# Late expert tiles of a mixture-of-experts block, written out without a loop and with one table read for each tile

## The chip, the cores and the metric

The kernel runs on one core of a Trainium2 chip. It is one program for the core's five instruction streams: TensorE (PE, matmuls), VectorE (DVE), ScalarE (ACT), GpSimd (POOL) and SyncE (SP, here only DMA issue). They run beside each other and meet at semaphores. The metric is the device time of one execution in microseconds, the median over several runs.

## The reference: what is computed

A batch of 4 sequences of 1024 tokens with 128 features passes two residual blocks. The first is a causal similarity gate; the second, which the change touches, sends each token to one of eight experts:

```python
x = x + ga * attn(layernorm(x) * (1 + ca) + sa)
h = layernorm(x) * (1 + cb) + sb
top1 = argmax(softmax(h @ router_W + router_b))         # one of 8 experts a token
y = relu(h @ W1[top1] + b1[top1]) @ W2[top1] + b2[top1] # 128 -> 512 -> 128, all float32
x = x + gb * prob[top1] * y
```

## The kernel before

In the first part (until about 157 us) the program works through eight halves of 512 tokens: layer norms, the similarities of the first block, and the router. POOL scatters each finished token row (388 floats) into a DRAM tensor `expert_rows`, grouped by expert. Afterwards the rows are worked off in tiles of 128 rows that all belong to one expert. There can be at most 39 of them (TILES). The first eight (EARLY) come from a first table, which is ready after half of the tokens; the other 31, tiles 8 to 38, come from the final table. The tables lie in SBUF: `tile_exp` holds the expert of each tile, `tile_row` the first row of its data.

Since the expert is known only at run time, an engine reads the number from the table into a register and uses it as an offset: ACT into W1 (L637), DVE into the biases b1 and b2 (L912, L918), PE into W2 (L1193). SP reads `tile_row` and uses it as the address of the load. Such a read is the instruction TENSOR_LOAD. `window` (L293 in the profile) reads eight neighbouring values at once; the tables are laid out in windows of eight values that start every six tiles, because one step works on three tiles at a time.

The three engines run in steps. In step s, `tile_step` does on each engine its part of three tiles:

- PE transposes tile s (L1178), multiplies tile s-1 by W1 (four products, L1185, eight passes in the trace), and multiplies tile s-2 by W2 (four products, L1193, eight passes).
- ACT copies the W1 of tile s's expert (L637) and the transposed tile (L639), then applies Relu to tile s-1 (L644).
- DVE adds b1 to tile s-1 (L912), then finishes tile s-2: b2, the token numbers, the gate, the residual (L918, L920, L922, L924).

An engine's stream is in order, so a step's instructions come out in this order on each. Six buffers `tb` hold loaded tiles; SP loads tile n when tile n-6 is finished (L354, waits for `t_fin`). POOL sends finished tiles out by an indirect DMA (L521). Between stages two buffers alternate.

Steps 0 to 7 are written out. Steps 8 to 37 are a loop of five iterations of six steps in the instruction stream of PE, ACT and DVE (`late_steps`, L308): a read of eight values at its head, six steps, an addition and a branch at its end. Steps 38 to 40 follow it, after one more read of eight. SP and POOL have loops of their own over the same tiles.

Of the kernel before, what the change touches and what calls it, by code (L numbers as in the profile page):

```python
# [38 lines left out]
E, F = 8, 512  # L39
FC = F // P  # L40
TOKENS = B * T
TILES = (TOKENS + E * (P - 1)) // P
REGION = TOKENS + P
# [7 lines left out]
SLOTS = 6  # L51
WINDOWS, WINDOW = TILES // SLOTS + 1, SLOTS + 2


EARLY = (TOKENS // 2 - E * (P - 1)) // P
# [14 lines left out]
def build(nc, x_d, ema_d, decay_d, tau_d, blend_d, seq_d, rw_d, rb_d, w1_d, b1_d, w2_d, b2_d, c_d, wmod_d, out_d):  # L70
    ctx = ExitStack()
    with ctx:
        def sb(name, shape, dt=f32):
            return ctx.enter_context(nc.sbuf_tensor(name, shape, dt))
# [64 lines left out]
        on = sb("on", [P, NT, D])  # L139
# [42 lines left out]
        tile_exp = sb("tile_exp", [1, WINDOWS * WINDOW], i32)  # L182
        tile_row = sb("tile_row", [1, WINDOWS * WINDOW], i32)
# [68 lines left out]
        def half(buf, u):  # L252

            a = H * (u % 2)
            return buf[:, a:a + H, :] if len(buf.shape) == 3 else buf[:, a:a + H]

        def half_x(u):
            return x_d[u // 2][T // 2 * (u % 2):T // 2 * (u % 2 + 1)].rearrange("(t p) d -> p t d", p=P)
# [29 lines left out]
        def window(eng, table, i):  # L288

            at = table[0:1, i * WINDOW:i * WINDOW + WINDOW] if isinstance(i, int) else \  # L290
                table[0:1, bass.ds(i * WINDOW, WINDOW)]
            top = E - 1 if table is tile_exp else E * REGION + (DUMMY - 1) * P
            _, values = nc.values_load_multi_w_load_instructions(  # L293
                at, engines=[eng.engine], min_val=0, max_val=top,
                skip_runtime_bounds_check_because="the table is made on chip within these bounds whatever the counts are")
            return values

        def early_steps(eng, step):


            eng.wait_ge(S["table0_d"], 1)
            first = window(eng, tile_exp, 0)
            return lambda s: step((s - 2) // SLOTS, (s - 2) % SLOTS, lambda d: first[s - d])

        def late_steps(eng, step):

            eng.wait_ge(S["table_d"], 1)
            with eng.Fori(1, (TILES - 3) // SLOTS) as i:  # L308
                now = window(eng, tile_exp, i)
                for j in range(SLOTS):  # L310
                    step(i, j, lambda d: now[2 + j - d])
            last = window(eng, tile_exp, (TILES - 3) // SLOTS)
            for j in range(3):
                step((TILES - 3) // SLOTS, j, lambda d: last[2 + j - d])

        def lives(i, j, d):

# [3 lines left out]
        @block.sync  # L321
        def _(sp):
            sp.dma_start(c4[:, :], c_d).then_inc(S["ld_c"], 16)

            def load_xa(u):
                if u >= 2:
                    sp.wait_ge(S["xn1_d"], u - 1)
                sp.dma_start(half(xa, u), half_x(u)).then_inc(ld_xa[u % 2], 16)

            def load_xr(u):  # L330
                if u >= 2:
                    sp.wait_ge(S["x1_d"], u - 1)
                sp.dma_start(half(xr, u), half_x(u)).then_inc(ld_xr[u % 2], 16)

            load_xa(0)
            sp.dma_start(wmod[:, :], wmod_d).then_inc(S["ld_wmod"], 16)
            load_xa(1)
            load_xr(0)
            load_xr(1)
            sp.wait_ge(S["consts"], CONSTS)  # L340
            sp.dma_start(rows_d[E * REGION:E * REGION + DUMMY * P, :].rearrange("(j p) c -> p j c", p=P),
                         pad_row[:, :].unsqueeze(1).to_broadcast([P, DUMMY, ROW])).then_inc(S["dummy_out"], 16)
            load_xa(2)
            load_xa(3)
            for u in range(2, HALVES):
                if u + 2 < HALVES:
                    load_xa(u + 2)
                load_xr(u)

            def load(i, slot, at):  # L350

                if not isinstance(i, int) or i > 0:
                    sp.wait_ge(S["t_fin"], (i - 1) * SLOTS + slot + 1)
                sp.dma_start(tb[slot][:, :], rows_d[bass.ds(at[slot], P), :]).then_inc(loaded[slot], 16)  # L354


            sp.wait_ge(S["table0_d"], 1)
            at = window(sp, tile_row, 0)
            for u in range(HALVES // 2):
                sp.wait_ge(rows_out[u % RING], 16 * H)  # L360
            for slot in range(SLOTS):
                load(0, slot, at)

            sp.wait_ge(S["pad_at_d"], 1)
            _, pads = nc.values_load_multi_w_load_instructions(
                pad_at[0:1, :], engines=[sp.engine], min_val=0, max_val=E * REGION - P,
                skip_runtime_bounds_check_because="an expert has at most all tokens")
            for e in range(E):
                sp.dma_start(rows_d[bass.ds(pads[e], P), :], pad_row[:, :]).then_inc(S["pads_out"], 16)
            for slot in range(EARLY - SLOTS):  # L370
                load(1, slot, at[SLOTS:])
            sp.wait_ge(S["table_d"], 1)
            at = window(sp, tile_row, 1)
            for n, q in enumerate(rows_out):
                sp.wait_ge(q, 16 * H * len(range(n, HALVES, RING)))
            sp.wait_ge(S["pads_out"], 16 * E)
            sp.wait_ge(S["dummy_out"], 16)

            for slot in range(EARLY - SLOTS, SLOTS):
                load(1, slot, at)  # L380
            with sp.Fori(2, TILES // SLOTS) as i:
                at = window(sp, tile_row, i)
                for slot in range(SLOTS):
                    load(i, slot, at)
            at = window(sp, tile_row, TILES // SLOTS)
            for slot in range(TILES % SLOTS):
                load(TILES // SLOTS, slot, at)
            for slot in range(SLOTS):
                sp.wait_ge(stored[slot], 16 * ((TILES - 1 - slot) // SLOTS + 1))

        @block.gpsimd
        def _(pool):
# [121 lines left out]
            def put(i, j, _):  # L514

                if not lives(i, j, 2):
                    return
                n, slot, rnd = tile_at(i, j, 2)
                pool.wait_ge(S["t_fin"], n + 1)
                pool.sem_inc(S["put_turn"], 1)  # L520
                pool.indirect_dma_start(out_rows, bass.IndirectOffsetOnAxis(ap=tok[slot][:, :], axis=0),  # L521
                                        ob[slot][:, :], None, bounds_check=last_row, oob_is_err=False)\
                    .then_inc(stored[slot], 16)
            for n in range(SLOTS):
                put(0, n, None)
            with pool.Fori(1, (TILES - 3) // SLOTS) as i:
                for j in range(SLOTS):
                    put(i, j, None)
            for j in range(3):
# [3 lines left out]
        def _(act):  # L533
# [124 lines left out]
            for m in range(-1, HALVES):  # L658
# [26 lines left out]
                if m == HALVES - 1:  # L685
                    act.wait_ge(S["ld_w1"], 16)
                    early = early_steps(act, tile_step)
                    early(0)
# [14 lines left out]
            for n in range(2, EARLY):  # L703
                early(n)
            late_steps(act, tile_step)

        @block.vector
        def _(dve):
# [298 lines left out]
            dve.wait_ge(S["ld_b"], 16)  # L1007
            dve.wait_ge(S["b1_ok"], 1)
            early = early_steps(dve, tile_step)
            early(0)  # L1010
            router_at(HALVES - 1, place)
# [52 lines left out]
        def _(pe):  # L1064
# [131 lines left out]
            for m in range(-1, HALVES):  # L1196
                run_at(m, sims)
                if m == HALVES - 2:
                    pe.wait_ge(S["pl_d"], 2)
                    pe.wait_ge(S["hots_d"], 2)  # L1200
                    pe.matmul(p_count, ones_h[:, :], hot_sum[:, :], start=True, stop=True).then_inc(S["cnt0_d"], 1)
                run_at(m, ema_sims)
                router_at(m, router)
                if m < HALVES - 1:
                    run_at(m, lambda _: keep_warm(WARM[m % 2]))
                else:

                    pe.wait_ge(S["mx_d"], H * HALVES)
                    pe.wait_ge(S["fam_d"], HALVES)
                    pe.wait_ge(S["onT_d"], HALVES)  # L1210
                    pe.wait_ge(S["ld_w1"], 16)
                    pe.wait_ge(S["ld_w2"], 16)
                    early = early_steps(pe, tile_step)
                    early(0)
                run_at(m + 1, turn_on)
                run_at(m - 1, turn_h2)
                router_at(m, rank)
# [34 lines left out]
```

## Time and profile before

| | us |
|---|---|
| median of 3 runs | 254.26 |
| lowest and highest | 253.42 and 256.72 |
| span of the profiled execution | 250.5 |

| engine | busy us | share of the span |
|---|---|---|
| PE | 188.2 | 75% |
| PE weight load | 139.2 | 56% |
| DVE | 177.1 | 71% |
| ACT | 137.1 | 55% |
| POOL | 137.5 | 55% |

How to read this: busy time counts only instructions that compute or that POOL spends on a DMA. A read of a table into a register, a branch and a wait are not busy time. They appear under the engine's queue, with a q behind its name (PEldq is PE's). "Issue" as the cause of idle time says that the engine waited for nothing that the profile shows. Matmuls are pipelined: the next starts before the last has ended, so the time from start to start tells more than the length of one.

### The profile page before, as it was taken

How to read it: one execution, taken by the hardware profiler on the slowest of the kernel's cores; microseconds unless marked ns; L12 is line 12 of the kernel's file. 1: busy time of each engine (PE TensorE's matmuls, PEld its weight loads, DVE VectorE, ACT ScalarE, POOL GpSimd, SP SyncE). 2: the span in 40 equal slices, each digit the busy share in tenths (PEclk: the TensorE clock that was granted, in tenths of full speed). 3: DMA queues.
4: the chain of work that ended last, by engine and by line, in shares of the span. 5: the costliest groups of instructions: out<-in, count | busy, mean ns of one | idle time of the engine just before them, and what ended most of it. 6: DMA issues, size and time to landing. Idle time of an engine off the chain costs nothing.

```text
span 250.5 us, 4660 instructions
## 1 busy us (share of the span) xinstructions
PE 188.2 (75%) x1113; PEld 139.2 (56%) x1114; DVE 177.1 (71%) x610; ACT 137.1 (55%) x386; POOL 137.5 (55%) x155
## 2 busy tenths in 40 slices
PE   1790469869898498989775345989989898989940
PEld 0140244435456254556444334878989898989930
DVE  3640336998899969798999374987878787878750
ACT  2320848576767586857482182266656565656610
POOL 8330433565747489886847757735363535353540
PEclk9999999995999959965999575599999999999995
DMA  5979711111202021221104913694343435353200
GB/s 151 304 242 330 225 43 43 42 43 44 78 7 82 4 97 42 104 66 63 66 32 150 294 54 128 235 306 138 122 132 113 136 99 143 110 153 97 65 2 0
DMA packets 22729, 28.72 MB, mean 115 GB/s; under 512 B 3210, under 2 KB 18352, under 8 KB 22712
## 3 DMA queue, kind: packets, MB, share of 16 engines
q1 hardware_dynamic: 16280, 15.32, 20.6%
q0 software_dynamic: 3296, 8.46, 9.4%
q10 hardware_dynamic: 3136, 4.75, 6.2%
q8 instruction: 6, 0.10, 0.2%
q14 instruction: 11, 0.09, 0.1%
HBM read 17.08 MB, written 11.89 MB: 116 GB/s over the span
## 4 chain that ended last, share of the span: by engine, by line
PE 36%; DVE 18%; ACT 13%; POOL 12%; issue 11%; ACTq 5%; DMA 2%; POOLq 1%; DVEq 0%; SPq 0%
PE banks L1193 13%; PE banks L1185 13%; ACT xn L547 5%; ACTq L657 4%; POOL expert_rows L484 4%; PE banks L1134 4%; ACT junk L583 3%; DVE rows L793 3%; POOL rstd L442 2%; PE banks L1178 2%; POOL h L458 2%; DVE mx L773 2%; POOL rows L462 2%; DMA wmod<-in_L_wmod 2%; ACT mods L564 1%
## 5 line engine op out<-in xcount | busy, mean ns | idle before, releaser
L521 POOL DMA_INDIRECT out_x<-ob,tok x39 | 38.3, 982 | 42.8 <-DVE ob L924 41.0
L1134 PE MATMUL banks<-onT 128*128 128x512 f32 (+3 forms) x96 | 44.8, 602 | 5.8 <-DVE mx L773 3.8
L1185 PE MATMUL banks<-h2s,w1s 128*128 128x128 f32 x312 | 44.2, 288 | 0.0
L1193 PE MATMUL banks<-w,hid 128*128 x312 | 42.5, 280 | 1.9 <-ACT hid L644 1.9
L484 POOL DMA_INDIRECT expert_rows<-rows,pos x32 | 33.7, 1052 | 13.7 <-issue 7.9
L644 ACT ACTIVATE hid<-hidb 128x512 f32<-128x512 f32 x39 | 24.6, 630 | 30.3 <-DVE hidb L912 30.2
L1185 PEld LDWEIGHTS banks<-h2s,w1s 128*128 128x128 f32 x312 | 40.4, 202 | 0.3
L1193 PEld LDWEIGHTS banks<-w,hid 128*128 128x128 f32 x312 | 38.7, 195 | 2.4 <-issue 2.3
L912 DVE TENSOR_TENSOR hidb<-banks,b 128x512 f32<-128x512 f32 x39 | 26.9, 691 | 8.1 <-PE banks L1185 6.4
L1134 PEld LDWEIGHTS banks<-onT 128*128 128x128 f32 x96 | 18.7, 227 | 20.3 <-issue 11.0
L773 DVE TENSOR_REDUCE mx<-banks 128x1 f32<-128x128 f32 (+7 forms) x32 | 24.0, 751 | 6.3 <-PE banks L1136 5.9
L474 POOL TENSOR_TENSOR og<-out,mods 128x512 f32<-128x512 f32 x8 | 10.1, 1268 | 28.4 <-DVE out L758 15.8
L637 ACT ACTIVATE w1s<-w 128x512 f32 x39 | 24.0, 616 | 2.9 <-issue 2.9
L442 POOL TENSOR_TENSOR rstd<-var,minus_half 128x4 f32<-128x4 f32 x16 | 16.3, 1019 | 9.9 <-DVE var L728 9.1
L1077 PE MATMUL banks<-mod,pick 4*128 4x256 f32 (+1 forms) x16 | 11.7, 880 | 9.5 <-ACT mods L564 7.9
L1178 PE MATMUL banks<-ident,tb 128*128 128x128 f32 x39 | 11.6, 299 | 8.3 <-DMA tb<-expert_rows 4.2
L918 DVE TENSOR_TENSOR y<-banks,b 128x128 f32<-128x128 f32 x39 | 11.4, 291 | 9.0 <-PE banks L1193 9.0
L1102 PE MATMUL banks<-ones_h 128*128 128x512 bf16 x66 | 17.5, 416 | 0.0
L547 ACT ACTIVATE xn<-xa,nbias,rstd 128x128 f32<-128x128 f32 x32 | 13.1, 478 | 6.5 <-DVE nbias L738 6.5
L599 ACT ACTIVATE on<-out,rn 128x128 f32<-128x128 f32 x32 | 10.2, 390 | 9.9 <-POOL rn L442 9.9
L547 ACT ACTIVATE xn<-rows,nbias,rstd 128x128 f32<-128x128 f32 x32 | 13.1, 481 | 4.6 <-DVE nbias L806 4.6
L1108 PE MATMUL banks<-ident,on 128*128 128x128 f32 x32 | 6.1, 323 | 11.0 <-ACT on L599 11.0
(173 smaller groups left out, 332.5 us busy)
## 6 DMA issues: line engine op xcount, KB each, us to landing
tb<-expert_rows SPq DMA_DIRECT2D x39, 194.0 KB, 2.4
xa<-in_L_attn_x SPq DMA_DIRECT2D x8, 256.0 KB, 2.7
xr<-in_L_attn_x SPq DMA_DIRECT2D x8, 256.0 KB, 2.7
w<-in_L_ffn_W ACTq DMA_DIRECT2D x1, 2048.0 KB, 9.2
expert_rows<-pad_row SPq DMA_DIRECT2D x8, 194.0 KB, 3.9
expert_rows<-pad_row SPq DMA_DIRECT2D x1, 1358.0 KB, 7.1
out_x<-ob,tok POOLq DMA_INDIRECT x39, 2.3
b<-in_L_ffn_b ACTq DMA_DIRECT2D x1, 512.0 KB, 16.1
```

The lines of the kernel that those rows point to most:

```text
L442: pool.tensor_tensor(out, in_, minus_half[:, 0:in_.shape[1]], ALU.pow).then_inc(done, 1)
L484: pool.indirect_dma_start(rows_d[:, :], bass.IndirectOffsetOnAxis(ap=pos_ring[group_of(u)[0] % 3][:, at:at + 1], axis=0), rows_ring[u % RI ...
L521: pool.indirect_dma_start(out_rows, bass.IndirectOffsetOnAxis(ap=tok[slot][:, :], axis=0), ob[slot][:, :], None, bounds_check=last_row, oo ...
L547: ins = act.activation(out[:, at, :], src(t), ACT.Identity, bias=nbias[:, at:at + 1], scale=rstd[:, at:at + 1])
L637: act.activation(w1s[slot % 2][:, :], w1[:, bass.ds(expert(0) * F, F)], ACT.Copy).then_inc(S["t_w1s"], 1)
L644: act.activation(hid[slot % 2][:, :], hidb[slot % 2][:, :], ACT.Relu).then_inc(S["t_hidr"], 1)
L773: dve.tensor_reduce(mx[:, at:at + 1], p_sim[t % 2][:, 0:(at + 1) * P], AX.X, ALU.max).then_inc(S["mx_d"], 1)
L912: dve.tensor_tensor(hidb[slot % 2][:, :].rearrange("p (c n) -> p c n", c=FC), p_hid[slot % 2].rearrange("p (c n) -> p c n", c=FC), bias, A ...
L1102: pe.matmul(p_on, ones_h[:, :], ones_h[:, :].unsqueeze(1).to_broadcast([P, H, P]), start=True, stop=True)
L1134: ins = pe.matmul(p_sim[t % 2][:, c:c + w], mine, onT[:, c:c + w], start=True, stop=not last)
L1185: ins = pe.matmul(p_hid[slot % 2][:, c * P:(c + 1) * P], w1s[slot % 2][:, c * P:(c + 1) * P], h2s[slot % 2][:, :], start=True, stop=True)
L1193: ins = pe.matmul(p_y[slot % 2], hid[slot % 2][:, c * P:(c + 1) * P], w2[:, bass.ds(expert(2) * (FC * D) + c * D, D)], start=(c == 0), sto ...
```

## The change

The late steps are written out. In place of `window`, a new function `tile_value` reads one value; each engine reads three values before the first late step and then, after step s, the value of tile s+1. A read whose value an engine never uses is dropped when the program is built: ACT needs only the tile of the present step, so it makes one read at the start and not three. SP reads one address before each load, and POOL's loop is written out with no reads in it.

```diff
+        def tile_value(eng, table, n):
+
+            i = max(0, n // SLOTS if n >= EARLY else 0)
+            at = i * WINDOW + n - i * SLOTS
+            _, values = nc.values_load_multi_w_load_instructions(
+                table[0:1, at:at + 1], engines=[eng.engine], min_val=0, max_val=E - 1 if table is tile_exp else E * REGION,
+                skip_runtime_bounds_check_because="the table is made on chip within these bounds whatever the counts are")
+            return values[0]
...
             eng.wait_ge(S["table_d"], 1)
-            with eng.Fori(1, (TILES - 3) // SLOTS) as i:
-                now = window(eng, tile_exp, i)
-                for j in range(SLOTS):
-                    step(i, j, lambda d: now[2 + j - d])
-            last = window(eng, tile_exp, (TILES - 3) // SLOTS)
-            for j in range(3):
-                step((TILES - 3) // SLOTS, j, lambda d: last[2 + j - d])
+            ahead = {n: tile_value(eng, tile_exp, n) for n in range(EARLY - 2, EARLY + 1)}
+            for s in range(EARLY, TILES + 2):
+                step((s - 2) // SLOTS, (s - 2) % SLOTS, lambda d: ahead[s - d])
+                ahead.pop(s - 2)
+                if s + 1 < TILES:
+                    ahead[s + 1] = tile_value(eng, tile_exp, s + 1)
...
-            with sp.Fori(2, TILES // SLOTS) as i:
-                at = window(sp, tile_row, i)
-                for slot in range(SLOTS):
-                    load(i, slot, at)
-            at = window(sp, tile_row, TILES // SLOTS)
-            for slot in range(TILES % SLOTS):
-                load(TILES // SLOTS, slot, at)
+            for n in range(2 * SLOTS, TILES):
+                load(n // SLOTS, n % SLOTS, {n % SLOTS: tile_value(sp, tile_row, n)})
...
-            with pool.Fori(1, (TILES - 3) // SLOTS) as i:
+            for i in range(1, (TILES - 3) // SLOTS):
```

The order of instructions on PE at the start of the late steps, before the change (ISA and REGISTER_ALU rows are register operations; `loaded2` is the arrival of tile 8, in the third buffer):

```order
L1193 MATMUL banks<-w,hid 128x128
L308 UNCONDITIONAL_BRANCH [waits table_d]
L308 ISA
L293 TENSOR_LOAD tile_exp
L1176 ISA
L67 ISA [waits loaded2]
L1178 MATMUL banks<-ident,tb 128x128 [waits t_h2s]
L1181 REGISTER_ALU
L1185 MATMUL banks<-h2s,w1s 128x128 [waits t_hidb,t_h2s,t_w1s]
```

The same place on PE after the change, up to the end of step 8 and the start of step 9 (the lines are three higher, so that L1181, L1188 and L1196 are the former L1178, L1185 and L1193):

```order
L302 TENSOR_LOAD tile_exp [waits table_d]
L302 TENSOR_LOAD tile_exp x2
L1181 MATMUL banks<-ident,tb 128x128 [waits t_h2s,loaded2]
L1188 MATMUL banks<-h2s,w1s 128x128 [waits t_hidb,t_h2s,t_w1s]
L1188 MATMUL banks<-h2s,w1s 128x128 x3
L1196 ISA [waits t_y1,t_hidr]
...
L1196 MATMUL banks<-w,hid 128x128
L302 TENSOR_LOAD tile_exp
L1181 MATMUL banks<-ident,tb 128x128 [waits t_h2s,loaded3]
```

The head with its branch is gone, and a TENSOR_LOAD stands between the last matmul of a step and the transpose of the next, at the end of each of the steps 8 to 37.

DVE between two steps inside the loop, before:

```order
L922 TENSOR_TENSOR y<-y,tb 128x128 [waits t_y1]
L924 TENSOR_TENSOR ob<-y,tb 128x128 [waits t_y2]
L909 REGISTER_ALU
L912 ISA [waits t_hidr,t_hid]
L912 TENSOR_TENSOR hidb<-banks,b 128x512
```

And after (L925, L927 and L915 are the former L922, L924 and L912):

```order
L925 TENSOR_TENSOR y<-y,tb 128x128 [waits t_y1]
L927 TENSOR_TENSOR ob<-y,tb 128x128 [waits t_y2]
L302 TENSOR_LOAD tile_exp
L915 ISA [waits t_hidr,t_hid]
L915 TENSOR_TENSOR hidb<-banks,b 128x512
```

A TENSOR_LOAD has taken the place of the register addition, between the last work on one tile and the first on the next.

## Rows read from the trace of the kernel before

**Rows 1.** The page, chain of work that ended last, shares by engine.
```profile
PE 36%; DVE 18%; ACT 13%; POOL 12%; issue 11%; ACTq 5%; DMA 2%; POOLq 1%; DVEq 0%; SPq 0%
```

**Rows 2.** Timeline of PE at the loop's exit: start us, length us, instructions [idle before].
```profile
231.22 0.27 PE L1178 MATMUL banks<-ident,tb 128*128 128x128 f32 x1
...
232.22 1.06 PE L1193 MATMUL banks<-w,hid 128*128 x8
233.12 0.27 PE L1178 MATMUL banks<-ident,tb 128*128 128x128 f32 x1
...
234.12 1.06 PE L1193 MATMUL banks<-w,hid 128*128 x8
235.60 0.30 PE L1178 MATMUL banks<-ident,tb 128*128 128x128 f32 x1 [0.42 <-issue]
...
236.70 0.39 PE L1193 MATMUL banks<-w,hid 128*128 x2
```

**Rows 3.** Busy time by loop iteration: start:end, length, engines' busy us, PE clock, DMA.
```profile
173.31:185.84 12.53, 11.76 (x102) 11.50 (x103) 9.89 (x32) 8.12 (x19) 6.19 (x7) 1.00 0.45 138
...
210.90:223.44 12.54, 11.75 (x103) 11.50 (x103) 9.61 (x30) 8.00 (x18) 5.91 (x7) 1.00 0.45 128
```

**Rows 4.** Waits from 173 to 236: total us, times, longest us.
```profile
SPq L354 <- DVE ob L924: 38.8, 28, 1.8
...
ACT hid L644 <- DVE hidb L912: 20.8, 31, 1.2
...
PE banks L1178 <- issue: 4.0, 6, 0.8
```

**Rows 5.** Timeline of DVE at the loop's exit.
```profile
234.08 0.29 DVE L924 TENSOR_TENSOR ob<-y,tb 128x128 f32<-128x128 f32 x1
234.43 0.69 DVE L912 TENSOR_TENSOR hidb<-banks,b 128x512 f32<-128x512 f32 x1
235.33 0.29 DVE L918 TENSOR_TENSOR y<-banks,b 128x128 f32<-128x128 f32 x1 [0.21 <-PE banks L1193]
...
235.98 0.29 DVE L924 TENSOR_TENSOR ob<-y,tb 128x128 f32<-128x128 f32 x1
237.01 0.69 DVE L912 TENSOR_TENSOR hidb<-banks,b 128x512 f32<-128x512 f32 x1 [0.73 <-PE banks L1185]
```

**Rows 6.** Timeline of PE at the loop's entry.
```profile
170.77 0.27 PE L1178 MATMUL banks<-ident,tb 128*128 128x128 f32 x1
...
173.31 0.33 PE L1178 MATMUL banks<-ident,tb 128*128 128x128 f32 x1 [0.47 <-issue]
...
175.40 0.27 PE L1178 MATMUL banks<-ident,tb 128*128 128x128 f32 x1
```

**Rows 7.** Line L293, table reads 160 to 236, entry, exit: ns min/median/max, starts.
```profile
L293 SPq TENSOR_LOAD <-tile_row x6: 522/530/533, 166.9 to 224.4; - x6
L293 PEldq TENSOR_LOAD <-tile_exp x6: 591/600/749, 172.3 to 234.7; - x6
L293 ACTq TENSOR_LOAD <-tile_exp x6: 546/552/563, 173.0 to 235.3; - x6
L293 DVEq TENSOR_LOAD <-tile_exp x5: 602/718/749, 173.8 to 223.8; - x5
...
L293 PEldq TENSOR_LOAD <-tile_exp x1: 742/742/742, 172.3 to 172.3; - x1
...
L293 PEldq TENSOR_LOAD <-tile_exp x1: 749/749/749, 234.7 to 234.7; - x1
...
L293 DVEq TENSOR_LOAD <-tile_exp x1: 605/605/605, 236.2 to 236.2; - x1
```

**Rows 8.** Line L308, loop instructions of PE at the exit: ns min/median/max, starts.
```profile
L308 PEldq ALU_OP  x1: 32/32/32, 234.5 to 234.5; - x1
L308 PEldq COMPARE_BRANCH  x1: 83/83/83, 234.5 to 234.5; - x1
```

**Rows 9.** Busy time and PE clock (after the five engines) of two earlier stretches.
```profile
118.30:138.80 20.50, 13.78 (x76) 8.57 (x76) 19.15 (x67) 10.03 (x34) 14.47 (x14) 1.00 0.26 90
138.80:145.60 6.80, 3.90 (x20) 3.25 (x21) 1.88 (x14) 2.20 (x8) 3.86 (x4) 0.50 0.73 238
```

**Rows 10.** Timeline of PE around 139 us.
```profile
139.44 0.47 PE L1178 MATMUL banks<-ident,tb 128*128 128x128 f32 x1 [4.24 <-DMA tb<-expert_rows]
```

## The prediction

> **What bounds the kernel now.** I read the chain of work that ended last first. PE holds the largest share of it, 36% [rows 1], but that is a mean over two different halves. The change touches only the second half, the expert tiles from tile 8 on, so I read that stretch by itself: PE in order of time [rows 2], then busy time by loop iteration [rows 3], then the waits [rows 4].
>
> Inside a loop iteration PE runs its tiles without a gap. One step's transpose (L1178) starts at 231.22 and the next at 233.12, so a step takes 1.90 us, and no idle time stands beside those rows [rows 2]. The engines around it have room: over the whole stretch ACT waited 20.8 us for DVE, and SP 38.8 us for finished tiles [rows 4]. POOL, which sends the results out, is busy 5.9 us of an iteration's 12.53 [rows 3]. DVE looks less loaded than it is. Its step goes L912 at 234.43, L918 at 235.33, L924 at 235.98 [rows 5], that is 0.90 + 0.65, and from L924 at 234.08 to L912 at 234.43 another 0.35: again 1.90. So DVE has hardly any slack beside PE.
>
> At the loop's edges this breaks. An iteration of six steps should take 6 x 1.90 = 11.37 us (1.895 each, more exactly) but takes 12.53 [rows 3]: 1.16 us are lost at each of four back edges. The engine sat idle for "issue", which names no other engine: 4.0 us in six places [rows 4]. The entry into the loop costs 0.83: L1178 goes from 170.77 over 173.31 to 175.40 where two steps should give 3.80 and 4.63 passed [rows 6]. The exit costs 0.68: L1193 runs from 234.12 to 236.70, 2.58 for a step of 1.90 [rows 2].
>
> **What the change removes.** Four back edges, one entry, one exit: 4 x 1.16 + 0.83 + 0.68 = 6.15 us. That is the most it can win, as every load of the table would have to be free. The update of registers between matmuls (L1181 and the like) goes too; I cost it at nothing, because PE issues it while its array still works, and step after step shows no idle time [rows 2]. POOL's loop and its branch vanish as well; POOL idles about half of each iteration, so nothing there. The same holds for SP.
>
> **What it adds.** PE and DVE get three reads of a table value in a row before the first late tile, and then one read at the end of each of 30 steps; before they made one read in six steps. ACT gets 31, SP 27. So what does one read cost on the path? The trace holds this operation, with eight values each: on PE 600 ns at the median, on DVE 718, on ACT 552, on SP 530 [rows 7]. The best sample is the loop's exit, where a read follows a step and nothing is fetched from elsewhere by a taken branch. PE's read took 749 ns and started at 234.7, while the step's L1193 matmuls ran until 235.2 (234.12 and 1.06); that head start of 0.5 us did not hide it. PE stood idle 0.42 us and the step came to 2.58 us [rows 2, 7]. At the entry too a read of 742 ns that was issued early left the engine waiting [rows 6, 7], whereas those at the back edges, issued after the branch, took about 600. I take from this that a PE read ends about half a microsecond after the last matmul is issued, however early it stands in the queue. The addition and the branch that stand before the exit's read, 83 ns at least for the branch [rows 8], therefore buy back next to nothing when they go. PE's step with a read: 2.58, at best some 0.05 less.
>
> DVE has no cover for its read at all, because its own step was full. At the exit L924 started at 235.98, the 605 ns read at 236.2, and L912 at 237.01: 1.03 in place of 0.35 [rows 5, 7]. Its step is then 0.90 + 0.65 + 1.03 = 2.58, less about 0.1 for the addition and the branch, 2.48; with the 718 ns of the other reads it is 2.6. So PE and DVE come out alike, near 2.5 to 2.6, and they wait side by side, not one after the other: the read on DVE starts as PE works on the matmuls that L912 needs. Behind the read on PE stand the transpose and the matmuls of the next step; behind DVE's stands L912, and behind that ACT's Relu (L644) and PE's L1193. ACT has 20.8 us of waiting over 31 tiles, 0.67 each, against a read of 0.55, and a longer step gives it more [rows 4, 7]. SP reads before it waits for a finished tile, and it waits 1.4 us each time (38.8 over 28), so 0.53 is hidden [rows 4, 7]. If those covers were gone, each would add its own 0.5 at most in place of PE's, not on top.
>
> The unknown is that the new read brings one value and not eight. No row has a read of one value. Above, it can cost what eight cost. Below, the bound is nothing: a register addition on PE costs no visible time. The rows say little on how the time splits, but the four engines read the same eight values in 530 to 718 ns, which looks like a way to memory and back rather than a cost by value. I take 0.05 to 0.1 off for seven values less: a step of 2.50 us.
>
> The Trainium skill, page "DMA: Bandwidth & Descriptors", section on latency and other measured facts, gives a tensor_load a floor of about 600 ns and says that the compiler unrolls to spread it. By that floor a step would be 2.55 and the sum 1.5 us higher. The rows above agree on 600 for eight values; none shows one value.
>
> The sum: 30 steps x (2.50 - 1.90) = +18.0. The first three reads: the entry's 0.83, less 0.2 for four register operations of the loop's head (32 ns each as an addition has [rows 8], with about as much between), plus two reads of 0.6 and the issue between = +1.95. Removed: -6.15. Together **+13.8 us**. The profiled execution's span of 250.5 becomes 264.3. The median of the three runs, 254.26, is 3.8 above that span; with the same 3.8 the forecast is **268.0 us**, 5.4% slower.
>
> **The rivals.** *The read of one value is short or hidden, and the loop's end wins.* Then a step stays at 1.90 and all of the 6.15 comes in, 248 us. It decides at the point where 30 steps and the start add 6.15: a step longer by less than (6.15 - 1) / 30 = 0.17 us. For this PE would have to run its read under the half microsecond of matmuls that it has already issued, and DVE, which hides nothing, would have to read in about 0.15 us. For it speaks that no row has one value; against it the exit, where an early start on PE saved nothing. 6 in 100. The Trainium skill, page "Runtime: NRT & Kernel Launch", section on instruction fetch, holds that a taken branch can break the prefetch of instructions and that full unrolling is preferred where possible. That rule points this way; the rows bear it out for a part only: a back edge cost 1.16 and the exit without a taken branch 0.68, so 0.48 is the branch's and the rest is there in straight code too.
>
> *A read of half length.* If most of the 0.6 goes by value, a read takes about 0.3, a step 2.2: 30 x 0.3 + 1.4 - 6.15 = +4.2, so 258.5. 9 in 100.
>
> *PE's clock falls.* With 1.96 us of busy time (11.75 over six steps [rows 3]) in 2.50, PE would be busy 78% and idle at every step; now it is at 94%. The clock stood at full level, 2.4 GHz, through 118.3 to 138.8 with PE busy 13.78 of 20.50 us, 67%, and at half, 1.2 GHz, for the 6.8 us after 138.8 [rows 9], when PE had stood idle for 4.24 us before 139.44 [rows 10]. The gaps here would be 0.6, which speaks against. If it happens, the passes of a tile take twice their time, 1.8 us more: in 6.8 us 1.6 tiles get done and not 2.7, a loss of 2.8 us each time. Three such stretches give 276. 10 in 100.
>
> *The change doesn't reach the path*, as reads are made where the engines wait anyway, and it comes out within 2% by another sum, such as a read of 0.25: 254 to 259. 5 in 100, beside a part of the half-length case.
>
> **How the numbers follow.** My forecast with steps of 2.4 to 2.65 has 70 in 100, and gives +10.8 to +18.3, 265 to 272.5. The range takes in the upper part of the half-length case and the first clock stretches: 260 to 276. About 2% is what a measurement of this kernel can tell from no change, so the bounds are 249.2 and 259.3. Faster: the short read, 0.06. Same: the last rival and half of the half-length case, 0.09. Slower: 0.85.
>
> **What would show it.** In the changed kernel's profile the loads of the table should stand 33 times on PE's queue in the late part, each about 0.55 to 0.75 us; L1178 should follow L1178 at 2.5 us with an idle time of about 0.4 for "issue" at each of 30 steps, none larger at every sixth; DVE's L924 to L912 should be 0.9 to 1.0. If single reads last 0.2 or PE shows no gap, the price of a read is wrong. If the step is well above 2.6, something waits in turn that I took as side by side, or the clock fell.

## The result, and the profile after

| | before | changed |
|---|---|---|
| median of 18 runs each, us | 253.47 | 252.05 |
| lowest and highest, us | 252.05 and 256.72 | 250.7 and 255.6 |
| span of the profiled execution, us | 250.5 | 250.4 |

The ratio of changed to before is 0.993, with a 95% interval from 0.990 to 0.996: 0.7% faster, which is 1.8 us. A few executions of either kernel fall into a slower state; the ratio leaves them out, the medians in the table, which are 1.4 us apart, do not. The gain is clear of the noise, but it lies well within the 2% that the prediction counted as "same", and its direction is opposite to that of the forecast of 268.0 us, whose range began at 260.

The two spans are nearly equal because the part ahead of the late tiles, which the change doesn't touch, took 1.66 us longer in the profiled execution of the changed kernel. I therefore measure the late part by itself, from the transpose of step 7 to that of step 38: 64.83 us before (170.77 to 235.60, the ends are in [rows 6] and [rows 2]) and 63.19 after (172.43 to 235.63). The difference, 1.64 (from unrounded times), lies between the 1.4 and the 1.8 above.

The table reads of the changed kernel (ns min/median/max, first and last start); they answer to [rows 7]:

```profile
L302 PEldq TENSOR_LOAD <-tile_exp x33: 296/306/453, 173.7 to 235.0; - x33
L302 DVEq TENSOR_LOAD <-tile_exp x33: 299/305/370, 175.3 to 236.6; - x33
L302 ACTq TENSOR_LOAD <-tile_exp x31: 274/277/296, 174.5 to 235.7; - x31
L302 SPq TENSOR_LOAD <-tile_row x27: 269/279/283, 176.1 to 228.9; - x27
```

The counts are as forecast. The length is not: one value takes 0.30 us on PE and DVE, where eight took 0.60 and 0.72.

PE at the start of the late steps, which answers to [rows 6], and then two later steps:

```profile
172.43 0.27 PE L1181 MATMUL banks<-ident,tb 128*128 128x128 f32 x1
...
175.00 0.30 PE L1181 MATMUL banks<-ident,tb 128*128 128x128 f32 x1 [0.50 <-issue]
...
176.98 0.27 PE L1181 MATMUL banks<-ident,tb 128*128 128x128 f32 x1
```

```profile
181.00 0.27 PE L1181 MATMUL banks<-ident,tb 128*128 128x128 f32 x1
181.11 1.06 PE L1188 MATMUL banks<-h2s,w1s 128*128 128x128 f32 x8
182.07 1.16 PE L1196 MATMUL banks<-w,hid 128*128 x8
183.06 0.27 PE L1181 MATMUL banks<-ident,tb 128*128 128x128 f32 x1
183.17 1.06 PE L1188 MATMUL banks<-h2s,w1s 128*128 128x128 f32 x8
184.07 0.52 PE L1196 MATMUL banks<-w,hid 128*128 x3
```

The transposes follow the W2 products at once (0.99 us from L1196 at 182.07 to L1181 at 183.06, against 0.90 in [rows 2], but L1196 itself lasts 1.16 here and not 1.06), though a read stands between them. No idle time is listed. What is late is the start of L1196: 0.96 us after L1188, not 0.89. On DVE in the same stretch:

```profile
180.58 0.69 DVE L915 TENSOR_TENSOR hidb<-banks,b 128x512 f32<-128x512 f32 x1 [0.26 <-PE banks L1188]
181.31 0.29 DVE L921 TENSOR_TENSOR y<-banks,b 128x128 f32<-128x128 f32 x1
...
181.96 0.29 DVE L927 TENSOR_TENSOR ob<-y,tb 128x128 f32<-128x128 f32 x1
182.50 0.69 DVE L915 TENSOR_TENSOR hidb<-banks,b 128x512 f32<-128x512 f32 x1 [0.24 <-issue]
183.37 0.29 DVE L921 TENSOR_TENSOR y<-banks,b 128x128 f32<-128x128 f32 x1 [0.18 <-PE banks L1196]
...
184.03 0.29 DVE L927 TENSOR_TENSOR ob<-y,tb 128x128 f32<-128x128 f32 x1
184.57 0.69 DVE L915 TENSOR_TENSOR hidb<-banks,b 128x512 f32<-128x512 f32 x1 [0.26 <-issue]
```

From L927 to the next L915 it now takes 0.54 us, against 0.35 in [rows 5]; here the read shows. Over steps 9 to 37 a step takes 2.007 us in the mean (176.98 to 233.18, 28 steps), against 1.895 without an edge. That is 3.1 us over 28 steps, while four back edges of 1.16 us are gone.

My theory after this, called A in the expectations: PE hides its read under matmuls it has already issued. DVE's read lengthens the way from its last work on one tile to the b1 addition of the next, and this way lies in a ring of two steps. The ring can be read off: L915 at 180.58, ACT's Relu at 181.30 for 0.63, L1196 at 182.07 for 1.16, L921 at 183.37, L927 at 184.03, L915 at 184.57, in all 3.99 us for two steps, so 2.00 for one. ACT's row for it:

```profile
181.30 0.63 ACT L647 ACTIVATE hid<-hidb 128x512 f32<-128x512 f32 x1 [0.78 <-DVE hidb L915]
```

Any walk from one L915 to the second after it adds up to two steps. What speaks for a ring is that each link starts right after the end of the one before: 0.03 us after it for the Relu, 0.14 for L1196, 0.14 for L921, 0.25 for L915 behind the read. In the kernel before one link had a little room: this Relu ended at 233.89, and L1193 began 0.23 us later, at 234.12 [rows 2].

```profile
233.26 0.63 ACT L644 ACTIVATE hid<-hidb 128x512 f32<-128x512 f32 x1 [0.59 <-DVE hidb L912]
```

The rivals: the reads cost on PE, or the longer code costs by itself.

### The profile page after: what moved, and what is told of

The parts are those of the page before. It is cut to its first block, busy times and chain, and to the rows that moved or that the text cites. A ratio compares the mean times of both kernels' runs of the same rounds, so it can differ in the third digit from the quotient of the medians.

```text
span 250.4 us, 4511 instructions
## 1 busy us (share of the span) xinstructions
PE 190.3 (76%) x1113; PEld 141.1 (56%) x1113; DVE 176.9 (71%) x609; ACT 136.5 (55%) x385; POOL 137.6 (55%) x155
## 4 chain that ended last, share of the span: by engine, by line
PE 38%; DVE 18%; POOL 12%; ACT 12%; issue 10%; ACTq 5%; DMA 2%; POOLq 1%; DVEq 1%; SPq 0%
PE banks L1196 14%; PE banks L1188 12%; PE banks L1137 6%; ACTq L660 4%; ACT xn L550 4%; POOL expert_rows L487 4%; DVE rows L796 3%; POOL rstd L445 2%; ACT junk L586 2%; POOL h L461 2%; DMA wmod<-in_L_wmod 2%; DVE mx L776 2%; PE banks L1181 2%; POOL rows L465 2%; ACT mods L567 1%
## 5 line engine op out<-in xcount | busy, mean ns | idle before, releaser
L1196 PE MATMUL banks<-w,hid 128*128 x312 | 43.7, 284 | 1.9 <-ACT hid L647 1.8
L1188 PE MATMUL banks<-h2s,w1s 128*128 128x128 f32 x312 | 44.6, 289 | 0.0
L1196 PEld LDWEIGHTS banks<-w,hid 128*128 128x128 f32 x312 | 38.8, 195 | 3.4 <-issue 2.7
L1188 PEld LDWEIGHTS banks<-h2s,w1s 128*128 128x128 f32 x312 | 40.4, 203 | 0.0
L915 DVE TENSOR_TENSOR hidb<-banks,b 128x512 f32<-128x512 f32 x39 | 27.0, 691 | 9.1 <-issue 4.8
L921 DVE TENSOR_TENSOR y<-banks,b 128x128 f32<-128x128 f32 x39 | 11.3, 291 | 6.3 <-PE banks L1196 5.5
L1181 PE MATMUL banks<-ident,tb 128*128 128x128 f32 x39 | 11.6, 297 | 4.8 <-DMA tb<-expert_rows 4.3
L461 POOL TENSOR_TENSOR h<-hm,mods 128x512 f32<-128x512 f32 x8 | 10.1, 1266 | 8.9 <-DVE hm L748 8.9
```

The costliest lines, as they stand in the source:

```text
L915: dve.tensor_tensor(hidb[slot % 2][:, :].rearrange("p (c n) -> p c n", c=FC), p_hid[slot % 2].rearrange("p (c n) -> p c n", c=FC), bias, A ...
L1188: ins = pe.matmul(p_hid[slot % 2][:, c * P:(c + 1) * P], w1s[slot % 2][:, c * P:(c + 1) * P], h2s[slot % 2][:, :], start=True, stop=True)
L1196: ins = pe.matmul(p_y[slot % 2], hid[slot % 2][:, c * P:(c + 1) * P], w2[:, bass.ds(expert(2) * (FC * D) + c * D, D)], start=(c == 0), sto ...
```

## The experiments

"Step" is the mean from the transpose of step 9 to that of step 37, "late part" that from step 7 to step 38, both in us and from the profiled execution. The ratio is to the kernel before, which ran on the same chip beside each set; its medians there were 254.64 us (e1 to e4), 253.9 (e5 to e8) and 254.1 (e9).

| kernel | median us | ratio (95% interval) | step | late part |
|---|---|---|---|---|
| before | 253.47 | 1 | 2.061 | 64.83 |
| changed | 252.05 | 0.993 (0.990 to 0.996) | 2.007 | 63.19 |
| e1, DVE's read behind L915 | 250.73 | 0.986 (0.981 to 0.991) | 1.924 | 60.48 |
| e2, no loop, reads of eight | 250.0 | 0.984 (0.979 to 0.989) | 1.971 | 61.47 |
| e3, eight values each step | 289.72 | 1.143 (1.135 to 1.151) | 2.967 | 96.98 |
| e4, four values each step | 269.32 | 1.057 (1.051 to 1.063) | 2.426 | 78.36 |
| e5, all reads covered | 249.87 | 0.986 (0.981 to 0.992) | 1.929 | 59.70 |
| e6, changed again | 251.75 | 0.994 (0.990 to 0.997) | 2.007 | 63.18 |
| e7, PE reads twice | 257.54 | 1.013 (1.006 to 1.020) | 2.134 | 66.73 |
| e8, eight values, from a multiple of four | 258.7 | 1.022 (1.015 to 1.030) | 2.177 | 68.88 |
| e9, DVE reads twice | 258.63 | 1.018 (1.010 to 1.026) | 2.212 | 68.73 |

### e1: DVE's read behind its first instruction

The same number of reads and the same code, but on DVE the read stands behind L915, which keeps the engine busy for 0.69 us.

```diff
@@ DVE's tile_step
                        .then_inc(S["t_hidb"], 1)
+                    if mid[0] is not None:
+                        mid[0]()
@@ late_steps; inside is true for DVE alone
+                def read():
+                    if s + 1 < TILES:
+                        ahead[s + 1] = tile_value(eng, tile_exp, s + 1)
+                mid[0] = read if inside else None
...
-                if s + 1 < TILES:
-                    ahead[s + 1] = tile_value(eng, tile_exp, s + 1)
+                if not inside:
+                    read()
```

> The changed kernel with one edit: DVE's read of the next tile's value stands behind its first instruction of the step (the b1 addition, 0.69 us) and not at the step's end. Theory A: the changed kernel's step is 2.01 us because DVE's read of 0.30 us, at the step's end, adds 0.18 us to the way from the last work on a tile to the next b1 addition, and that way lies in a ring of two steps DVE - ACT - PE - DVE (3.99 us); PE hides its own read. Behind the addition the read is hidden, the step falls to 1.90 us, 29 steps give 3.2 us: about 249.0 where the changed kernel has 252.05 and the kernel before 253.47, ratio to before 0.981. Theory B: the reads on PE, or the fetching of the longer code, make the step 2.01; then the step stays at 2.0 and the ratio at 0.993.

Measured: 250.73 us, a ratio of 0.986, and a step of 1.924 where the changed kernel has 2.007. DVE in order of time (L922, L930, L936 are L915, L921, L927 here):

```profile
185.34 0.29 DVE L936 TENSOR_TENSOR ob<-y,tb 128x128 f32<-128x128 f32 x1
185.69 0.69 DVE L922 TENSOR_TENSOR hidb<-banks,b 128x512 f32<-128x512 f32 x1
186.59 0.29 DVE L930 TENSOR_TENSOR y<-banks,b 128x128 f32<-128x128 f32 x1 [0.21 <-PE banks L1205]
```

The 0.35 us from the last work on a tile to the next addition are back. PE still makes a read each step, of 0.30 us, and ACT too. So the place of DVE's read made up three quarters of what a step had gained in length, 0.083 of 0.112, and that is about half of the 0.18 that the read adds to a ring of two steps. One thing moved with it: PE's reads, of which the longest took 0.453 us in the changed kernel, take at most 0.318 here, in the mean 0.04 less. At what e7 below shows for a longer read on PE, 0.127 for 0.33, that is worth some 0.015 of the 0.083. The other 0.03 are not explained; code length and PE's read remain possible for them, and no run takes PE's read away alone.

### e2: written out, with the reads of eight values

SP's reads are again of eight as well, in a part of the edit that is not shown.

```diff
-            ahead = {n: tile_value(eng, tile_exp, n) for n in range(EARLY - 2, EARLY + 1)}
-            for s in range(EARLY, TILES + 2):
...
+            for i in range(1, (TILES - 3) // SLOTS + 1):
+                now = window(eng, tile_exp, i)
+                for j in range(SLOTS if i < (TILES - 3) // SLOTS else 3):
+                    step(i, j, lambda d: now[2 + j - d])
```

> Written out like the changed kernel, but with the reads of eight values in every sixth step as in the kernel before: only the loop is gone. Theory A: five steps of six take 1.90 us, every sixth takes 0.6 to 0.7 us more (the read of eight), as the exit did before; so five of these 6-step groups take 12.0 us each, against 12.53 in the loop. The time falls by 4 x 0.5 = 2 us below the kernel before, ratio 0.992. Theory B (longer code costs by itself): steps of 2.0 us here too, and a time of 255 us or more, ratio 1.008.

Measured: 0.984, better than the 0.992 expected. Three of six steps take 1.90. The read of eight spreads over the others, and a group of six takes 11.87 us (183.66 to 195.53) against 12.53 in the loop. PE around one read, and the reads there:

```profile
183.66 0.27 PE L1181 MATMUL banks<-ident,tb 128*128 128x128 f32 x1
...
184.66 1.06 PE L1196 MATMUL banks<-w,hid 128*128 x8
185.72 0.30 PE L1181 MATMUL banks<-ident,tb 128*128 128x128 f32 x1
```
```profile
L293 PEldq TENSOR_LOAD <-tile_exp x1: 597/597/597, 185.0 to 185.0; - x1
L293 ACTq TENSOR_LOAD <-tile_exp x1: 567/567/567, 185.7 to 185.7; - x1
L293 DVEq TENSOR_LOAD <-tile_exp x1: 595/595/595, 186.5 to 186.5; - x1
```

A read of 0.60 us, begun at 185.0 while the L1196 passes ran until 185.7 (184.66 and 1.06), delays the transpose by only 0.17 us: from L1196 to L1181 it takes 1.06 in place of 0.90. At the loop's exit a read of the same values came after an addition and a branch and delayed it by 0.58 [rows 2, 8]. Both times the transpose starts some 0.15 us after the read's end. The difference of 0.41 is the head start, as the exit's read began nearly 0.6 us behind the first W2 pass and this one 0.3, and the length, 0.75 against 0.60 [rows 7]. The two steps behind the read are longer as well, so that it costs a group 0.50 us in all (11.87 less six steps of 1.895). Longer code costs nothing that shows here, as three steps in six are at 1.90; so the rival of the code's length is out as the main cause.

### e3 and e4: eight or four values in each read

```diff
+            first = min(at, WINDOWS * WINDOW - 8)
             _, values = nc.values_load_multi_w_load_instructions(
-                table[0:1, at:at + 1], engines=[eng.engine], min_val=0, max_val=E - 1 if table is tile_exp else E * REGION,
+                table[0:1, first:first + 8], engines=[eng.engine], min_val=0, max_val=E - 1 if table is tile_exp else E * REGION,
-            return values[0]
+            return values[at - first]
```

For e4 the 8 is a 4.

> The changed kernel with every single read made a read of eight values, one of which is used. Theory A: a read takes 0.6 us on PE and DVE, the array's queue no longer covers it on PE, and the step comes to about 2.5 us (2.58 at the loop's exit before): about +15 us over the changed kernel, 267 us. That is the price on which the prediction rested. Rival: the gap at the loop's exit was caused by the loop and not by the read; then the step stays near 2.1 and the time under 257 us.

> The changed kernel with reads of four values. If a read costs a fixed part and a part by value (0.30 us for one, 0.60 for eight: 0.043 for each value), four take 0.43 us on PE and DVE. Theory A: PE has about 0.45 us of matmuls queued and still hides it, or nearly; DVE's way grows by 0.13 us, half of it in each step of the ring of two: step 2.07 to 2.10 us, 2 to 3 us above the changed kernel, about 254.5. Rival (DVE's read and PE's both on the path in one step): 2.14 us or more, 256 us.

Both expectations missed, by 23 and by 15 us. The reads of e3, then those of e4:

```profile
L303 PEldq TENSOR_LOAD <-tile_exp x33: 592/1933/2077, 177.3 to 272.2; - x33
L303 DVEq TENSOR_LOAD <-tile_exp x33: 593/1844/1969, 178.9 to 273.8; - x33
L303 ACTq TENSOR_LOAD <-tile_exp x31: 545/1748/1879, 178.0 to 273.2; - x31
```
```profile
L303 PEldq TENSOR_LOAD <-tile_exp x33: 335/998/1125, 175.3 to 251.2; - x33
```

A read of eight takes 0.59 us or 1.93 us, with nothing in between. Taken one by one against their place in the table, all 33 of PE are short where the first value's place is a multiple of four (16 bytes), and long elsewhere; with four values it is 0.34 and 1.00. `window` always began at a multiple of eight, so the kernel before had only short ones. The PE steps follow, with a gap of 0.7 to 1.4 us at most long reads and none at a short one (206.03 to 208.01):

```profile
202.88 0.30 PE L1182 MATMUL banks<-ident,tb 128*128 128x128 f32 x1 [0.78 <-issue]
...
206.03 0.30 PE L1182 MATMUL banks<-ident,tb 128*128 128x128 f32 x1 [0.99 <-issue]
...
208.01 0.27 PE L1182 MATMUL banks<-ident,tb 128*128 128x128 f32 x1
```

The reads are not all of it. At the start of the late steps three long reads stand in a row, PE is idle for 5.60 us, and its clock falls to half. Below are PE's rows there and the busy times of two stretches (the clock stands after the five engines):

```profile
183.64 0.45 PE L1182 MATMUL banks<-ident,tb 128*128 128x128 f32 x1 [5.60 <-issue]
183.88 1.93 PE L1189 MATMUL banks<-h2s,w1s 128*128 128x128 f32 x8
...
187.31 0.42 PE L1182 MATMUL banks<-ident,tb 128*128 128x128 f32 x1
...
181.40:188.10 6.70, 4.46 (x21) 4.49 (x22) 1.13 (x4) 0.91 (x2) 0.00 (x0) 0.50 0.04 12
190.00:270.00 80.00, 57.82 (x457) 53.09 (x456) 41.72 (x135) 38.48 (x81) 26.00 (x27) 1.00 0.32 87
```

Step 8 takes 3.67 us there (183.64 to 187.31) against 1.99 in e8, which makes the clock's part about 1.7 us. The gaps of up to 1.4 us later on left the clock at its full level.

### e8: eight values, always from a multiple of four

Against e3:

```diff
-            first = min(at, WINDOWS * WINDOW - 8)
+            first = min(at // 4 * 4, WINDOWS * WINDOW - 8)
```

> Every single read made a read of eight values as in the kernel where each step read eight, but with its first value at a multiple of four in the table (16 bytes), as all reads of the kernel before are. There reads from other places took 1.9 us on PE and those from a multiple of four 0.6. Theory A: every read takes 0.60 us; PE exposes about 0.2 us of it, DVE's step is its own limit with 0.72 + 0.65 + 0.83 = 2.20 us: 29 x 0.2 = 5.6 us above the changed kernel, 258. The prediction's price (2.50 to 2.58 us a step) would give 267. If alignment has nothing to do with it: 290 as in that kernel.

Measured 258.7 us and a step of 2.177, as theory A had it; its reads:

```profile
L303 PEldq TENSOR_LOAD <-tile_exp x33: 587/590/677, 173.4 to 240.3; - x33
L303 DVEq TENSOR_LOAD <-tile_exp x33: 593/597/729, 175.0 to 241.8; - x33
```

No read is long any more, and by the place of the first value 31 us of e3 are gone, with them the stretch at half clock. DVE's way from its last work on a tile to the next addition is 0.83 us, as expected:

```profile
198.05 0.29 DVE L928 TENSOR_TENSOR ob<-y,tb 128x128 f32<-128x128 f32 x1
198.88 0.69 DVE L916 TENSOR_TENSOR hidb<-banks,b 128x512 f32<-128x512 f32 x1 [0.54 <-PE banks L1189]
```

A read costs more here, 0.59 us on PE, than the 0.5 to 0.55 that the prediction's sum took, and still the kernel runs at 2.18 where the sum had 2.50. (The exit's step of 2.58 had a PE read of 0.75.)

### e7 and e9: two reads in a row, on PE or on DVE

```diff
-                    ahead[s + 1] = tile_value(eng, tile_exp, s + 1)
+                    ahead[s + 1] = [tile_value(eng, tile_exp, s + 1) for _ in range(reads)]
@@ e7: on PE; e9: on DVE
-            late_steps(pe, tile_step)
+            late_steps(pe, tile_step, reads=2)
```

> The changed kernel, but PE reads each value twice (two reads one behind the other, both used), so that PE's reads take 0.65 us a step. In the changed kernel PE's read starts about 0.5 us before the last pass of the step is issued and the next transpose could follow 0.1 us after that. Theory A: PE's cover is about 0.6 us, two reads and their issue need 0.8, so 0.1 to 0.2 us of each step is exposed: step 2.05 to 2.15 us, 1.5 to 4 us above the changed kernel, 254 to 256. Rival (PE's reads are never covered): 0.33 us a step more, 10 us, 262.

> The changed kernel, but DVE reads each value twice at the step's end (both used), PE once. Theory A: DVE's way from its last work on a tile to the next b1 addition grows from 0.53 to about 0.87 us. DVE's own round is then 0.72 + 0.65 + 0.87 = 2.24 us, and the ring of two steps (3.99 + 0.34) / 2 = 2.17: the larger decides, step 2.2 to 2.25 us, 29 x 0.2 = 6 us above the changed kernel, about 258. With PE's reads doubled instead the step was 2.13. Rival (the reads matter on PE as much as on DVE): 2.13 us here too, 255.5.

On PE a second read lengthens the step by 0.127 us (2.134), a little over a third of the 0.33 that it takes. The time is 257.54, more than expected; the late part accounts for 3.5 us of it against e6, and the profiled execution shows that step 7 also began 2.5 us later (174.47 against 172.01), in a part that the edit doesn't touch. On DVE a second read lengthens the step by 0.205 (2.212, expected 2.2 to 2.25). DVE's own round now decides, as these rows of e9 show (L916, L922, L928 are L915, L921, L927):

```profile
202.48 0.69 DVE L916 TENSOR_TENSOR hidb<-banks,b 128x512 f32<-128x512 f32 x1 [0.65 <-issue]
203.09 0.28 DVE L922 TENSOR_TENSOR y<-banks,b 128x128 f32<-128x128 f32 x1
...
203.74 0.29 DVE L928 TENSOR_TENSOR ob<-y,tb 128x128 f32<-128x128 f32 x1
204.72 0.69 DVE L916 TENSOR_TENSOR hidb<-banks,b 128x512 f32<-128x512 f32 x1 [0.69 <-issue]
```

When DVE waits for nobody, L922 follows L916 after 0.61 us. Its own round in the kernel before would then be 0.61 + 0.65 + 0.35 = 1.61 us, not 1.90.

### e5 and e6: every read covered, and the changed kernel again

e5 has e1's edit, which is not shown again, takes the values of tiles 5 to 7 from the registers that the early steps already hold, and reads tile 8's value at the end of step 7.

```diff
-            ahead = {n: tile_value(eng, tile_exp, n) for n in range(EARLY - 2, EARLY + 1)}
-            for s in range(EARLY, TILES + 2):
+            ahead = {n: eng_first[eng.engine][n] for n in range(EARLY - 3, EARLY)}
+            for s in range(EARLY - 1, TILES + 2):
```

> The kernel with DVE's read behind its b1 addition, and besides the values of tiles 5 to 7 taken from the registers of the first table's read, and tile 8's value read at the end of step 7, so that no three reads stand in a row at the start. Theory A (a read costs only what no work of its engine covers): steps of 1.92 us and no gap at the start of the late steps (0.66 us in the changed kernel, 2.55 us for that step): about 3.5 us below the changed kernel, ratio to before 0.980 or a little less, about 0.6 us below the kernel with only DVE's read moved. Theory B (the length of the code costs): within 0.3% of the kernel with DVE's read moved, as the gap at the start stays.

> The changed kernel once more, unaltered, beside the others on the same chip. Both theories: ratio to before about 0.993; under theory A it is 1.3% above the kernel with all reads covered.

e6 repeats the changed kernel: 251.75, and the late part within 0.01 us. e5 takes 249.87, 0.7% less than e6 beside it. Its late part is 3.5 us shorter than e6's, as expected, but the medians differ by 1.9 only, and the ratio of 0.986 misses the expected 0.980. Its start has no gap:

```profile
173.28 0.27 PE L1194 MATMUL banks<-ident,tb 128*128 128x128 f32 x1
...
175.18 0.27 PE L1194 MATMUL banks<-ident,tb 128*128 128x128 f32 x1
...
177.08 0.27 PE L1194 MATMUL banks<-ident,tb 128*128 128x128 f32 x1
```

Its late part, 59.70 us, is 5.1 below that of the kernel before and 0.8 below e1's. In the medians e1, e2 and e5 can't be told apart (their intervals overlap widely), and each is faster than the kernel before by 1.4 to 1.6%.

## Why the prediction was wrong

**What the loop costs: right.** The sum of 6.15 us was the excess of the late part over 31 steps of 1.895: 64.83 - 58.75 = 6.08.

**The number of reads and their places: right,** 33, 33, 31 and 27. The covers of ACT and SP held as well. From 175 to 236 us the waits of the changed kernel have one of PE for ACT, and none of PE or DVE for a tile's data:

```profile
PE banks L1196 <- ACT hid L647: 0.2, 1, 0.2
```

**The price of a read: the first step that failed.** The prediction took 0.6 us less 0.05 to 0.1, because four engines read the same eight values in similar times, which "looks like a way to memory and back rather than a cost by value". It is 0.30. The comparison of engines could not tell a cost by read from a cost by value, since all rows had eight values. The rival "a read of half length" had exactly this price, and was given 9 in 100 and 258.5 us, but its time was wrong too, by the next step. The Trainium skill, page "DMA: Bandwidth & Descriptors", section "Latency and other measured facts", gives a floor of about 600 ns; the runs show 0.30 for one value and 0.34 for four, so here the measurement decides. ACT's 552 ns and SP's 530 in [rows 7] stood below that floor already, so the rows agreed with it for PE alone.

**That head start "did not hide it": wrong, and of more weight.** From the exit the prediction concluded that a PE read ends half a microsecond after the last matmul is issued, however early it stands, and that the addition and the branch before it cost next to nothing. In e2 such a read, without these two, delayed the transpose by 0.17 us and not 0.58: they had cost it nearly 0.3 of its head start, and the read at the exit was 0.15 longer than the others, which the prediction also counted for nothing. e8 tests the two steps apart: with reads of 0.59 us the step is 2.177. The sum's 2.50 was thus at least 0.32 too long for want of cover, and the price of one value in place of eight takes off another 0.17 (2.007).

**"Its own step was full", of DVE: wrong in its reason.** Three intervals added up to 1.90 because DVE waited for PE within one of them, as the 0.21 us beside L918 in [rows 5] say; its own round was 1.61 at the least. At the exit, too, the 1.03 us before L912 were not the read's alone: the row says 0.73 for PE's L1185, and in e8 the way with a read of 0.6 is 0.83. What had hardly any slack was the ring of two steps through ACT and PE. The read's net 0.18 or 0.19 on it took up the 0.09 at L1193, and L1196 lasted 0.10 longer: 3.80 - 0.09 + 0.19 + 0.10 = 4.00, against 3.99 read off. So the read on DVE cost about half of its net length, 0.08 in each step (e1), and not the whole, as the prediction had it.

**The start:** 0.66 us for three reads in a row, forecast 1.95; three reads of 0.3 stood where one of 0.74 and the head of the loop had been. Even three reads of 0.59 cost 1.58 in e8 (3.48 less 1.90). Together: 28 steps x 0.11 = 3.1, first and last of the late part 0.66 and 0.55, the step after the first 0.09, in all 4.4, against 6.08 before, which gives the 1.64 us won. Of the +18.0 forecast for 30 steps some 3.8 came.

**The rivals.** The result, 252.05, lies between the times that they named, 248 on one side and 254 on the other. The gain came without the full cover of the winning rival (248 us), which needed a read of 0.15 us on DVE. Its turning point, 0.17 us a step, was sound: the step grew by 0.11 and the kernel won. "The change doesn't reach the path", within 2% by another sum, named 254 to 259; the change did reach the path, with 3.1 us lost in the steps and more than that won at the loop's edges. The clock stood at its full level, 2.4 GHz, through the late steps of the changed kernel (granted 1.00 from 172 to 235 us), and the gaps of 0.7 to 1.4 us in e3 left it there. The fall that the prediction feared did come once, in e3, but in an idle time of 5.60 us.

The written-out code of e2 saves 0.66 us in each group of six steps, with reads of the same values. The Trainium skill, page "Runtime: NRT & Kernel Launch", section "Instruction fetch mechanics", names the broken prefetch behind a taken branch as one reason why kernels prefer full unrolling; the trace agrees in the direction. How much of the 0.66 is the branch is not shown, since DVE's reads were also shorter in e2, 595 ns against a median of 718 [rows 7].

## What to carry to other kernels

A small cost on an engine's queue must be priced with what stands around it: ask first which ring of waits it lies in and over how many steps that ring runs, and put it behind an instruction that is longer than it is; here the place of one read was worth about 0.7%. Intervals that add up to the bottleneck's step do not prove that an engine is full; look for the wait inside them, and check in a ring that each link starts as the one before ends. And a sample at one end of a loop carries the loop's own instructions with it: before it serves as the price of something else, name what stood ahead of it in the queue.

## What the runs showed of the hardware

The time of a table read into registers depends on how many values it brings and on where it starts. On PE, at the median: one value 0.30 us, wherever it stands (but up to 0.45 in the changed kernel, for a cause that is open); four values 0.34 and eight 0.59 when the first is at a multiple of four values of 4 bytes; otherwise 1.00 and 1.93. This fits one access of some 0.24 us for each value where the start is off, and one for each four values where it is not, but reads of two or three values were not run, and the mechanism is only inferred. A table that is read by windows as here should have them start at multiples of 16 bytes: e3 against e8 shows what it costs if they don't.

PE starts a read while earlier matmuls are still queued. In e2 about 0.7 us of matmul time was left at its start, and a read of 0.60 us exposed 0.17. A second read of 0.30 in each step (e7) exposed 0.13.

PE's clock fell to 1.2 GHz (granted 0.50 from 181.4 to 188.1 us of e3) in the course of an idle time of 5.60 us, and stayed at 2.4 GHz (granted 1.00 from 190 to 270 us) with idle times of up to 1.4 us.

Left open: why the last late step takes 2.45 us in the changed kernel and its repetition but 2.08 in e1 and 1.89 in e5. It starts on DVE: L915 comes 0.90 us after L927 there and not 0.54, though nothing that the profile shows holds it, and the Relu and L1196 follow late.

```profile
232.24 0.29 DVE L927 TENSOR_TENSOR ob<-y,tb 128x128 f32<-128x128 f32 x1
233.14 0.69 DVE L915 TENSOR_TENSOR hidb<-banks,b 128x512 f32<-128x512 f32 x1 [0.61 <-issue]
```

Open too is why some steps of e1 and e5 take 1.98 and not 1.90.
